# Main loads of x issued by GpSimd with a bfloat16 destination instead of SyncE loads and ScalarE conversions

### Which function is being tuned?

```python
xf = x.astype(V.dtype)
xv = xf @ V
sum_sq = jnp.sum(xv * xv, axis=-1)
sq_sum = xf @ jnp.sum(V * V, axis=-1)
second_order = 0.5 * (sum_sq - sq_sum)
linear = g_bias + xf @ bias
return linear + second_order[:, None]
```

### What does the change do?

GpSimd issues the 192 main loads of x from int32 in HBM straight into the bfloat16 slots. It issues one when TensorE and VectorE are through with the slot's last chunk. TensorE and VectorE wait for the landing itself. The int32 slots serve the tail alone, whose eight loads SyncE issues with no wait, into semaphores of their own, and which ScalarE still converts. V stays on SyncE.

```diff
--- before.py
+++ after.py
@@ -104,6 +104,7 @@
         count_ps = ctx.enter_context(nc.psum_tensor("count_ps", [P, BANK], F32))
 
         x_landed = [sem(f"x_landed{s}") for s in range(BODY_CHUNKS)]
+        tail_landed = [sem(f"tail_landed{s}") for s in range(BODY_CHUNKS)]
         v_landed = [sem(f"v_landed{s}") for s in range(BODY_GROUPS)]
         v_tail_landed = sem("v_tail_landed")
         g_landed = sem("g_landed")
@@ -163,9 +164,6 @@
                         if not first:
                             sp.wait_ge(w_ready, (body - 1) * BODY_GROUPS + s + 1)
                         load_v(v_landed, body, s)
-                    if not first:
-                        sp.wait_ge(x_converted, (body - 1) * BODY_CHUNKS + k + 1)
-                    load_x(x_landed, body, k)
 
             def load_tail(slot_landed, c):
                 h, t, n, rows = TAIL_CHUNKS[c - CHUNKS]
@@ -182,8 +180,7 @@
             with sp.Fori(1, BODIES) as body:
                 load_body(body, False)
             for c in range(CHUNKS, ALL_CHUNKS):
-                sp.wait_ge(x_converted, c - BODY_CHUNKS + 1)
-                load_tail(x_landed, c)
+                load_tail(tail_landed, c)
 
             sp.wait_ge(y_ready, 1)
             sp.dma_start(out[:, :], y_sb[:, :]).then_inc(y_stored, 16)
@@ -214,21 +211,28 @@
             sp.wait_ge(y_stored, 16)
 
 
+        @block.gpsimd
+        def _(pool):
+            def load_converted(body, k):
+                pool.dma_start(x_bf[k][:, :], x_main[body * BODY_CHUNKS + k, :, :]).then_inc(x_landed[k], 16)
+
+            for k in range(BODY_CHUNKS):
+                load_converted(0, k)
+            with pool.Fori(1, BODIES) as body:
+                for k in range(BODY_CHUNKS):
+                    pool.wait_ge(chunk_summed, (body - 1) * BODY_CHUNKS + k + 1)
+                    pool.wait_ge(x_checked, (body - 1) * BODY_CHUNKS + k + 1)
+                    load_converted(body, k)
+
         @block.scalar
         def _(act):
-            def convert(body, k, first, width=CHUNK * BATCH, rows=P):
+            def convert(body, k, width, rows):
                 done = body * BODY_CHUNKS + k
-                act.wait_ge(x_landed[k], (body + 1) * 16)
-                if not first:
-                    act.wait_ge(chunk_summed, done - BODY_CHUNKS + 1)
-                    act.wait_ge(x_checked, done - BODY_CHUNKS + 1)
+                act.wait_ge(tail_landed[k], 16)
+                act.wait_ge(chunk_summed, done - BODY_CHUNKS + 1)
+                act.wait_ge(x_checked, done - BODY_CHUNKS + 1)
                 nc.scalar.copy(x_bf[k][0:rows, 0:width], x_int[k][0:rows, 0:width]).then_inc(x_converted, 1)
 
-            for k in range(BODY_CHUNKS):
-                convert(0, k, True)
-            with act.Fori(1, BODIES) as body:
-                for k in range(BODY_CHUNKS):
-                    convert(body, k, False)
             def move_mid(h):
 
                 act.wait_ge(chunk_summed, HALF_CHUNKS[h])
@@ -240,7 +244,7 @@
 
             for c in range(CHUNKS, ALL_CHUNKS):
                 _, _, n, rows = TAIL_CHUNKS[c - CHUNKS]
-                convert(c // BODY_CHUNKS, c % BODY_CHUNKS, False, n * BANK, rows)
+                convert(c // BODY_CHUNKS, c % BODY_CHUNKS, n * BANK, rows)
                 if c == HALF_0_AFTER:
                     move_mid(0)
             move_c(0)
@@ -302,9 +306,9 @@
                     dve.wait_ge(chunk_summed, (g - BODY_GROUPS + 1) * PER_GROUP)
                 split(v_raw[s], w_bf[s], GROUP, prep_step, g * PREP_STEPS, w_ready)
 
-            def check(c, k, width=CHUNK * BATCH, rows=P):
-
-                dve.wait_ge(x_converted, c + 1)
+            def check(c, k, arrived, count, width=CHUNK * BATCH, rows=P):
+
+                dve.wait_ge(arrived, count)
                 if not isinstance(c, int) or c > 0:
                     dve.wait_ge(x_checked, c)
                 top = top_bits[0:rows, 0:width]
@@ -318,7 +322,7 @@
                     landed = (body + 1 + (s + 1) // BODY_GROUPS) * 16
                     for q in range(PER_GROUP):
                         k = s * PER_GROUP + q
-                        check(body * BODY_CHUNKS + k, k)
+                        check(body * BODY_CHUNKS + k, k, x_landed[k], (body + 1) * 16)
                         if q == 0 and not (last and s == BODY_GROUPS - 1):
                             split_group(g, nxt, landed, not first or s + 1 >= BODY_GROUPS)
 
@@ -352,7 +356,7 @@
 
             def check_tail(c):
                 _, _, n, rows = TAIL_CHUNKS[c - CHUNKS]
-                check(c, c % BODY_CHUNKS, n * BANK, rows)
+                check(c, c % BODY_CHUNKS, x_converted, c - CHUNKS + 1, n * BANK, rows)
 
             def square(h):
 
@@ -412,9 +416,9 @@
 
         @block.tensor
         def _(pe):
-            def multiply(c, k, s, j0, first):
-
-                pe.wait_ge(x_converted, c + 1)
+            def multiply(body, k, s, j0, first):
+
+                pe.wait_ge(x_landed[k], (body + 1) * 16)
                 for j in range(CHUNK):
                     w = w_bf[s][:, j0 + j, :]
                     start = first and j == 0
@@ -436,11 +440,11 @@
                     s = k // PER_GROUP
                     if k % PER_GROUP == 0:
                         pe.wait_ge(w_ready, body * BODY_GROUPS + s + 1)
-                    multiply(body * BODY_CHUNKS + k, k, s, k % PER_GROUP * CHUNK, first and k == 0)
+                    multiply(body, k, s, k % PER_GROUP * CHUNK, first and k == 0)
 
             def multiply_tail(c):
                 h, t, n, rows = TAIL_CHUNKS[c - CHUNKS]
-                pe.wait_ge(x_converted, c + 1)
+                pe.wait_ge(x_converted, c - CHUNKS + 1)
                 for j in range(n):
                     w = w_bf_tail[0:rows, t + j, :]
                     x = x_bf[c % BODY_CHUNKS][0:rows, j * BANK:(j + 1) * BANK]
```

### What did one profiled run look like?

How to read it: one execution, slowest core, us unless ns; L and a number is a source line. 1 busy time by engine, 2 the same in 40 slices (tenths; PEclk the granted TensorE clock), 3 DMA queues, 4 the chain that set the end, 5 groups by cost and what they waited for, 6 DMA issues and landing times.

```text
span 537.0 us, 6748 instructions
## 1 busy us (share of the span) xinstructions
PE 373.8 (70%) x1556; PEld 140.2 (26%) x1581; DVE 441.0 (82%) x756; ACT 375.5 (70%) x206; POOL 0.2 (0%) x4
## 2 busy tenths in 40 slices
PE   3766777677767777776777677767777776777683
PEld 1322222222222222222222222222222222222232
DVE  6699878887888788878878887888788878888885
ACT  5766776777677767777776777677767777777783
POOL 0000000000000000000000000000000000000000
PEclk9998999999999999999999999999999999999997
DMA  8999999999999999999999999999999999999990
GB/s 345 408 425 419 417 423 420 420 419 420 421 420 418 420 421 421 418 421 420 419 421 421 420 418 421 421 421 419 420 421 421 419 421 420 420 419 421 420 348 5
DMA packets 36822, 217.90 MB, mean 406 GB/s; under 512 B 4272, under 2 KB 4400, under 8 KB 12240
## 3 DMA queue, kind: packets, MB, share of 16 engines
q1 hardware_dynamic: 36816, 217.83, 98.5%
HBM read 217.81 MB, written 0.00 MB: 406 GB/s over the span
## 4 chain that ended last, share of the span: by engine, by line
DMA 87%; ACT 9%; issue 1%; SPq 1%; DVE 1%; PE 0%; ACTq 0%; DVEq 0%
DMA x_int<-x_t 87%; ACT x_bf L225 9%; SPq L154 1%; DVE top_of_row L376 0%; SPq L157 0%; PE acc_hm L448 0%; ACTq L223 0%; DVE xv L363 0%; DVE low_sb L361 0%; PE acc_lc L449 0%; ACT mid_sb L235 0%; DVE top_bits L311 0%; ACTq L224 0%; PE count_ps L465 0%; DVE row_wide L378 0%
## 5 line engine op out<-in xcount | busy, mean ns | idle before, releaser
L225 ACT CAST x_bf<-x_int 128x2048 bf16<-128x2048 int32 (+1 forms) x200 | 371.7, 1860 | 151.7 <-DMA x_int<-x_t 150.9
L424 PE MATMUL acc_hm<-x_bf,w_bf 128*128 128x512 bf16 x767 | 231.9, 384 | 153.6 <-ACT x_bf L225 139.7
L311 DVE TENSOR_TENSOR top_bits<-top_bits,x_bf 128x2048 uint16<-128x2048 uint16 (+1 forms) x200 | 240.2, 1201 | 16.2 <-ACT x_bf L225 0.9
L424 PE MATMUL acc_lc<-x_bf,w_bf 128*128 128x512 bf16 x745 | 224.6, 381 | 0.1
L424 PEld LDWEIGHTS acc_hm<-x_bf,w_bf 128*128 128x128 bf16 x768 | 60.2, 98 | 290.7 <-ACT x_bf L225 228.5
L424 PEld LDWEIGHTS acc_lc<-x_bf,w_bf 128*128 128x128 bf16 x768 | 75.5, 98 | 92.0 <-issue 2.2
L277 DVE CAST w_bf<-v_raw 128x512 bf16<-128x512 f32 x48 | 20.5, 427 | 66.7 <-DMA v_raw<-v_main 66.7
L289 DVE TENSOR_TENSOR w_bf<-v_rest,w_bf 128x512 bf16<-128x512 f32 x48 | 33.2, 693 | 0.0
L282 DVE TENSOR_REDUCE v_sum<-v_sq 128x8 f32<-128x512 f32 (+1 forms) x49 | 33.2, 677 | 0.0
L278 DVE TENSOR_TENSOR v_sq<-v_raw 128x512 f32<-128x512 f32 x48 | 32.9, 685 | 0.0
L280 DVE TENSOR_TENSOR v_rest<-v_raw,w_bf 128x512 f32<-128x512 f32 x48 | 32.9, 685 | 0.0
(11 more groups left out here) (34 smaller groups left out, 19.2 us busy)
## 6 DMA issues: line engine op xcount, KB each, us to landing
x_int<-x_t SPq DMA_DIRECT2D x192, 1024.0 KB, 19.0
v_raw<-v_main SPq DMA_DIRECT2D x48, 260.0 KB, 16.9
x_int<-x_t SPq DMA_DIRECT2D x6, 512.0 KB, 13.8
x_int<-x_t SPq DMA_DIRECT2D x2, 160.0 KB, 10.8
v_raw_tail<-v_tail SPq DMA_DIRECT2D x1, 227.5 KB, 19.2
g_sb<-g_bias SPq DMA_DIRECT2D x1, 0.5 KB, 19.6
out<-y_sb SPq DMA_DIRECT2D x1, 4.0 KB, 1.4
```

Of the source, the lines that this page charges most:

```text
L225: nc.scalar.copy(x_bf[k][0:rows, 0:width], x_int[k][0:rows, 0:width]).then_inc(x_converted, 1)
L311: nc.vector.tensor_tensor(top, top, x_bf[k][0:rows, 0:width].bitcast(U16), ALU.max).then_inc(x_checked, 1)
L424: mm = nc.tensor.matmul(acc[h][:, :], cols, x_bf[k][:, at:at + BANK], start=start, stop=False)
```

### How long did it take before?

| what | value |
|---|---|
| time, median of 3 runs | 539.0 us |
| span of the profiled execution | 537.0 us |
| TensorE busy (matmul) | 373.8 us (70%) |
| VectorE busy | 441.0 us (82%) |
| ScalarE busy | 375.5 us (70%) |
| GpSimd busy | 0.2 us |
| DMA moved | 217.90 MB, mean 406 GB/s |
| chain that ended last | 87% DMA of x, 9% ScalarE's conversion |

### Faster or slower?

Run time stayed within half a per cent, up by 0.44%.

The changed kernel takes 541.49 us (median of 3, 540.74 to 542.43) where the kernel before takes 539.0: a ratio of 1.0044, 95% interval 1.0028 to 1.006. The profiled span went from 537.0 to 540.4 us.

What follows compares the result with a forecast made beforehand. The 16 DMA engines were taken to bound the body, which stays unchanged; 537.0 us plus 1 at the start and 3 at the end gives 541 us of span, 543 us timed, range 535 to 600.

Steps and rivals of the forecast that it cites:

- ScalarE does not set the body's pace: Body: the 16 DMA engines set the pace (share 1.02); the 371.7 us of conversions that go buy nothing there.
- the engines convert at the rate at which they read: Body: condition under which it keeps its 21.2 us for eight chunks; bytes read stay 218 MB, only those written halve.
- the start costs 1 us: Start: GpSimd replaces SyncE's 0.33 us issues, by estimate +1 us.
- the last main chunk comes last, near 522 us: End: tail loads no longer wait for conversions, so the last main chunk, not the last small tail load, lands last.
- the lull of the DMA engines: End: the stretch from 520 to 525 us, at DMA share 0.59, which was to fill.
- VectorE's work behind it, 8.5 us: End: checks, fold and squaring after the last main landing move the last squaring from 527.65 to near 530.5: +3 us.
- writing to SBUF limits the rate: Body, rival: with half the bytes written it shrinks until VectorE binds, near 465 us; no separate chance, faster overall 0.16.
- conversion slows the engines: Body, opposite rival: half rate near 1000 us, small loss per packet 560 to 600; no separate chance, slower overall 0.72.

### Why was the prediction right?

The forecast was 543 us: nothing gained or lost in the body, 1 us lost at the start and 3 at the end. Measured were 541.49 us and 3.4 us more of span. Direction and end are right; in the rest two errors cancelled, which was luck.

The main cause of the slowdown is the order of the loads at the end. In the changed kernel SyncE issues the tail's eight loads with no wait, so they share the DMA engines with the last main chunks, and the last main chunk, which holds up all that follows in program order, is multiplied at 521.52 us. With nothing changed but a wait that holds each tail load back until a main chunk of the last body (eight main chunks) has landed, it is multiplied at 517.50 and the span falls from 540.4 to 536.1 us; the time is then 537.91 against 539.61 before, a ratio of 0.9968, where the change as made has 1.0044.

The span's 3.4 us are four terms. The 16th chunk is first worked on at 50.89 us instead of 47.80. The 22 bodies between it and the last main chunk take 21.10 instead of 21.24 us each. What the last main chunk is late beyond that is put down to the tail's loads. From it to the end it is 18.9 us instead of 22.0: one conversion of 1.9 us is gone from this chain, and all but the end of the tail has landed by then (in the kernel before, with the tail's loads put ahead of the last eight main ones, this stretch took 21.0 us). In the table "begun" is ScalarE's conversion where there is one and TensorE's product where there is none, each as soon as the chunk has landed. "Tail held back" is the changed kernel with that wait. The last column is the kernel before with the main loads issued by GpSimd but left int32, each tail load still waiting for its slot; it took 543.0 us, a ratio of 1.0069:

| us | before | after | tail held back | GpSimd's queue, no conversion |
|---|---|---|---|---|
| 16th chunk begun | 47.80 | 50.89 | 50.52 | 49.81 |
| 22 bodies at their pace | 467.2 | 464.2 | 464.2 | 467.4 |
| last main chunk later than that | 0 | 6.4 | 2.8 | 2.6 |
| from it to the end of the span | 22.0 | 18.9 | 18.6 | 20.9 |
| span | 537.0 | 540.4 | 536.1 | 540.7 |

So of the 6.4 us the missing wait makes 3.6; the other 2.8 stay with it and come also with plain loads, once x and the tail go through two queues. Each column is one execution. The changed kernel's three spans ran from 538.8 to 540.4 us, and of two kernels whose code is the same up to the 16th chunk one began it at 47.80 and the other at 46.80 us, so the start is good to about 1 us only. The end does not hang on that: by all timed runs the wait alone moves the ratio from 1.0044 (1.0028 to 1.006) to 0.9968 (0.9955 to 0.998).

Point by point:

- That ScalarE does not set the body's pace and its conversions buy nothing there when they go: right. 364 us of ScalarE's work left, and the body's step moved by 0.14 us in 21.24. The row that told it was ScalarE's idle time, 151.7 us, 150.9 of it ended by landings of x, beside a DMA share above 1.
- That the engines convert at the rate at which they read, and the body keeps its 21.2 us for eight chunks: right within 0.7%. The body reads 8.92 MB a step (eight chunks of 1024 KB, two groups of V of 260 KB), 420 GB/s before and 423 after. The small gain, 3.0 us over 22 bodies, was not in the sum. With GpSimd's queue and no conversion the step was 21.25 us, so the gain belongs to the conversion, the halved writes or the slots' other release, not to the queue; which of them, no run tells.
- That the start costs 1 us, by GpSimd's longer issues: mis-sized, and the reason is not borne out. It was 3.1 us by the 16th chunk. GpSimd's issue takes 0.53 us against SyncE's 0.33 in the body, but at the start the first eight were out by 5.91 us (1.38 and 4.53) against 5.70 (3.76 and 1.94), so their length explains little. V's loads now run beside x and no longer behind it, which takes a part; how much, no run shows. GpSimd's queue alone, with no conversion, costs 2.0 us there. The 2.1 us too few at the start and the 3.0 us of gain left out in the body cancelled but for 0.9.
- That the last main chunk comes last, near 522 us, as the lull of the DMA engines fills: right in time and in what the chain hangs on. It came at 521.5, where before the last tail load landed at 524.33. It was not the very last: the small tail load issued at 492.87 landed 30.0 us later, at 522.9, but ScalarE came to it only after 526.97; the DMA share of the window from 520 to 525 us went from 0.59 to 0.04. That 522 held in spite of the later start is again the body's gain.
- That VectorE's work behind it, 8.5 us, puts the last squaring at 530.5 instead of 527.65: right in size, and less than the whole mechanism. The work took 9.2 us, from 521.50 to 530.68, and the squaring began at 531.21, after VectorE had been free for 0.52 us. What ended the wait was ScalarE: its last three tail conversions stand in its program behind a copy that needs the first half's products, so they began at 526.97, with TensorE's products and another copy behind them. VectorE's and ScalarE's chains came out 0.5 us apart.
- That writing to SBUF limits the rate, and the body shrinks until VectorE binds, near 465 us: did not come. With half the bytes written the step stayed at 21.10. With half the bytes read, no conversion, and as many written and as many packets, the span was 452.4 us and VectorE bound. That conversion slows the engines did not come either: with the same bytes read, the packets of the converting loads took 500 us on each engine and those of plain ones 484, and the step grew by nothing.

Of hardware queues and arbitration the Trainium skill (DMA: Bandwidth & Descriptors, Queues, rings and completion order) says that each DMA engine takes turns between the queue rows it has work for, a packet at a time. The trace agrees in that the two queues move side by side: with x on GpSimd's queue, V's loads on SyncE's land in 7.0 us instead of 16.9, and tail loads stretch the spacing of the last main chunks from 2.5 to 3.2 us. That the turns go by packets no run here shows. The Trainium skill's page SBUF — State Buffer (The DMA setup-cost knee) calls the ceiling of 436 GB/s a limit of the ports on the SBUF side. The trace does not bear it out for this load: half the bytes written left the rate of reading at 423 GB/s, against 420. That the converting itself stops near the same rate is not excluded.

### What carries over to other kernels?

Where the DMA engines are full and the bytes read stay, taking work from a compute engine buys little (0.3% here, once the order of the loads is put right); look instead at what the change does to the order of the loads at both ends. When loads are split over two issuing engines, the order that one queue gave is gone: small loads with no wait of their own overtake or dilute the loads that the longest chain hangs on, here for 4.3 us of span, and one wait brings that back; some of the loss stays with two queues even so (2.8 us here). Count for each end which transfer lands last and how much work in program order, on every engine, stands behind it.

### What did the runs show of the hardware?

- A load of 8 KB rows of int32 that the DMA engines convert to bfloat16 ran at the pace of a plain one: 21.10 us for eight chunks of 1 MB read and two groups of V, against 21.25 plain on the same queue. Their share of busy time reads 1.06 instead of 1.02.
- Packets of plain loads of 8 KB rows took 484 us on each of the 16 engines (89.6% of 540.7), as many of 4 KB rows 312 us (69.0% of 452.4): a factor of 0.64 for half the bytes.
- An issue of such a load, or of a plain one, takes GpSimd 0.53 us, and 192 of them 102 us in all; with VectorE busy 80% of the span they did not starve the queue (DMA share 1.06).
- With the kernel before and its tail loads, in rows of 2 KB, issued ahead of the last eight main ones in one queue, the windows with them moved 362 to 389 GB/s at a share of 1.04, main loads 420. In that kernel TensorE stood nearly idle from 500 to 510 us (0.63 us busy), and its granted clock was 0.55 there, near the lower of its two levels, 1.2 GHz.
